# A quantised attention stage: second-half values kept as floats in four places, integer copies as 32-bit words, three small steps on ScalarE

### Which function is being tuned?

```python
q = (x @ Wq + bq).reshape(1, B * N, H, hd)
kv = (cond @ Wkv + bkv).reshape(1, -1, 2, H, hd)
k, v = (kv[:, :, 0], kv[:, :, 1])
q, k, v = (jnp.transpose(a, (0, 2, 1, 3)) for a in (q * scale, k, v))
q = _fq_sym(q, axis=-1)          # scale max|q|/127, rounded
k = _fq_sym(k, axis=-1)
v = _fq_sym(v, axis=2)           # one scale per head and dimension, over all keys
attn = jnp.einsum('bhqd,bhkd->bhqk', q, k)
attn = jax.nn.softmax(attn.astype(jnp.float32), axis=-1)
attn = _fq_unsigned(attn, axis=-1)   # scale max/255, rounded, 0 to 255
out = jnp.einsum('bhqk,bhkd->bhqd', attn, v)
```

### What was edited?

The second half's values are no longer scaled early, stored and reloaded. All sixteen parts (two halves of eight, 12 chunks each) go through four places as floats; GpSimd scales each into the fp16 values, and in the second half waits until tile 3's products have read the part that it replaces. The copies out of PSUM move pairs of fp16 integers as one 32-bit integer; of the twelve per tile, ScalarE takes seven (six before) and VectorE five (six before), except in the last tile, where VectorE takes all. The exponential's bias, the diagonal matrix of inverse sums and the output's scale move from VectorE to ScalarE. In the early stage the running maximum of the values is taken one tick later.

```diff
-        if n % QC == 2 and 0 <= n // QC - 1 < NG:
+        if n % QC == 3 and 0 <= n // QC - 1 < NG:
             values_top(n // QC - 1)
...
-OUT_ON_VECTOR = {1: (0,), 2: (1,), 4: (3,), 6: (5,), 8: (7,), 11: (11,)}
-OUT_ON_SCALAR = {2: (2,), 3: (4,), 4: (6,), 5: (8, 9, 10)}
-VPART, NEXTPART = 12, 8
+OUT_ON_VECTOR = {1: (0,), 4: (3,), 6: (5,), 8: (7,), 11: (11,)}
+OUT_ON_SCALAR = {1: (1,), 2: (2,), 3: (4,), 4: (6,), 5: (8, 9, 10)}
+VPART, VSLOTS = 12, 4
...
         @block.sync
-            for k in range(2, NVP):
-                sp.wait_ge(sem["qa_v_ready"], k - 1)
-                load_values(core, sp, 0, k)
-            for k in range(INSLOTS):
-                load_values(core, sp, 1, k, NEXTPART)
-            for k in range(NNEXT - INSLOTS):
-                store_next(k)
-                load_values(core, sp, 1, k + INSLOTS, NEXTPART)
+            def values(n):
+                if n >= VSLOTS:
+                    sp.wait_ge(sem["qa_v_ready"], n - VSLOTS + 1)
+                load_values(core, sp, n)
+
+            for n in range(2, NVP + VSLOTS):
+                values(n)
             for u in range(NU):
                 sp.wait_ge(sem["qa_maxed"], (TILES - 1) * NU + u + 1)
...
-                if u % 2 == 0 and u // 2 < INSLOTS:
-                    store_next(NNEXT - INSLOTS + u // 2)
-            for j in range(OUTSLOTS):
-                sp.wait_ge(next_stored[j], ...)
-            for k in range(NVP):
-                load_next(k)
+            for n in range(NVP + VSLOTS, HALVES * NVP):
+                values(n)
+            sp.wait_ge(sem["qa_v_ready"], HALVES * NVP)
...
         @block.gpsimd
+            for n in range(HALVES * NVP):
...
+                values_loaded(core, pool, n)
+                if half:
+                    pool.wait_ge(sem["qa_pv"], (TILES - 1) * NU + (c1 - 1) // UCH + 1)
+                last = pool.tensor_tensor(vh[:, c0:c0 + full, :], given[:, 0:full, :], spread(over, 1, full), ALU.mult)
...
         @block.tensor
-                if i == 0:
-                    pe.wait_ge(sem["qa_v_ready"], chunks(u)[-1] // VPART + 1)
-                if i == TILES:
-                    for k in range(chunks(u)[0] // VPART, chunks(u)[-1] // VPART + 1):
-                        pe.wait_ge(vh_loaded[k], 32 if k == NVP - 1 else 16)
+                if i % TILES == 0:
+                    pe.wait_ge(sem["qa_v_ready"], i // TILES * NVP + chunks(u)[-1] // VPART + 1)
...
         @block.vector
-                dve.scalar_tensor_tensor(bias[:, i % 2:i % 2 + 1], top[:, i % 2:i % 2 + 1], core.q_minus[:, i:i + 1],
-                                         core.lnb[0:TR, :], ALU.mult, ALU.add).then_inc(sem["qa_bias"], 1)
...
-                    ins = dve.tensor_copy(rT[:, n % TTSLOTS, :], pt[:, n % 2, 0:UCH * TR])
+                    ins = dve.tensor_copy(words(rT[:, n % TTSLOTS, :]), words(pt[:, n % 2, 0:UCH * TR]))
...
-            closing = {1: summed, 2: inverted, 3: diagonal, 6: own_products, 7: own_sum, 8: output}
+            closing = {1: summed, 2: inverted, 6: own_products, 7: own_sum}
...
         @block.scalar
                 if k == 0:
+                    act.wait_ge(sem["qa_top"], i + 1)
+                    if i >= 2:
+                        act.wait_ge(sem["qa_exped"], (i - 1) * NP)
+                    act.activation(bias[:, i % 2:i % 2 + 1], top[:, i % 2:i % 2 + 1], ACT.Identity, bias=core.lnb[0:TR, :],
+                                   scale=core.q_minus[:, i:i + 1]).then_inc(sem["qa_bias"], 1)
                     act.wait_ge(sem["qa_bias"], i + 1)
                     if i >= 2:
-                        act.wait_ge(sem["qa_dz"], i - 1)
+                        act.wait_ge(sem["qa_summed"], i - 1)
...
-                act.activation(rT[:, n % TTSLOTS, :], pt[:, n % 2, 0:UCH * TR], ACT.Copy)\
+                act.activation(words(rT[:, n % TTSLOTS, :]), words(pt[:, n % 2, 0:UCH * TR]), ACT.Copy)\
...
+            def diagonal(i):
+                act.wait_ge(sem["qa_inverted"], i + 1)
+                if i >= 1:
+                    act.wait_ge(sem["qa_zb"], i)
+                act.activation(dz[:, :], core.ident[0:TR, 0:TR], ACT.Copy, scale=over[:, :]).then_inc(sem["qa_dz"], 1)
+
+            def output(i):
+                half, q0 = i // TILES, i % TILES * QT
+                act.wait_ge(sem["qa_own_sum"], i + 1)
+                act.activation(core.oT[:, half, q0:q0 + QT], out_q[:, :], ACT.Copy, scale=v_col[:, half:half + 1])\
+                   .then_inc(sem["qa_out"], 1)
...
                     exps(i, k)
+                    if i and k == 1:
+                        diagonal(i - 1)
                     if i and k == 3:
                         sums_out(i - 1)
+                    if i and k == NP - 1:
+                        output(i - 1)
```

More of the change, by code:

```diff
@@ L906, in sync @@
                     sp.wait_ge(self.v_stored[b % 2], 32 * (b // 2 + 1))
-                load_values(core, sp, 0, k)
+                load_values(core, sp, k)
         if n == NTICK - 1:
@@ L1114, with load_values @@
 TSLOTS, RSLOTS, TTSLOTS = NP + 1, 3, 3
-OUT_ON_VECTOR = {1: (0,), 2: (1,), 4: (3,), 6: (5,), 8: (7,), 11: (11,)}
-OUT_ON_SCALAR = {2: (2,), 3: (4,), 4: (6,), 5: (8, 9, 10)}
-VPART, NEXTPART = 12, 8
[L1120 to L1131, removed]
+OUT_ON_VECTOR = {1: (0,), 4: (3,), 6: (5,), 8: (7,), 11: (11,)}
+OUT_ON_SCALAR = {1: (1,), 2: (2,), 3: (4,), 4: (6,), 5: (8, 9, 10)}
+VPART, VSLOTS = 12, 4
+NVP = -(-NKC // VPART)
+def load_values(core, sp, n):
+    half, k = divmod(n, NVP)
+    c0, c1 = k * VPART, min((k + 1) * VPART, NKC)
     full = min(c1, KEYS // KROW)
     dims = slice(half * 128, (half + 1) * 128)
-    n = len(core.values_in[part])
-    place, loaded = core.values_in[part][k % n], core.v_loaded[part][k % n]
+    place, loaded = core.values_in[n % VSLOTS], core.v_loaded[n % VSLOTS]
     src = core.dram["v"][c0 * KROW:full * KROW, dims].rearrange("(c p) d -> p c d", p=KROW)
@@ L1138, in load_values, with values_loaded @@
     if full < c1:
[L1139 to L1146, removed]
+        sp.dma_start(place[0:min(KROW, KEYS - full * KROW), full - c0, :], core.dram["v"][full * KROW:KEYS, dims]).then_inc(loaded, 16)
+def values_loaded(core, eng, n):
+    short = sum(m % NVP == NVP - 1 for m in range(n % VSLOTS, n + 1, VSLOTS))
+    eng.wait_ge(core.v_loaded[n % VSLOTS], 16 * (n // VSLOTS + 1 + short))
 def stage_quantised_attention(core):
@@ L1154, in stage_quantised_attention @@
     names = ("qa_scored", "qa_maxed", "qa_top", "qa_bias", "qa_exped", "qa_turned", "qa_even_out", "qa_odd_out", "qa_pv",
-             "qa_v_ready", "qa_summed", "qa_inverted", "qa_dz", "qa_zb", "qa_zb_out", "qa_own", "qa_own_sum", "qa_out", "qa_v_turned", "qa_v_top", "qa_v_scaled", "qa_v_spread", "qa_v_over", "qa_next_ready", "qa_rows")
+             "qa_v_ready", "qa_summed", "qa_inverted", "qa_dz", "qa_zb", "qa_zb_out", "qa_own", "qa_own_sum", "qa_out", "qa_v_turned", "qa_v_top", "qa_v_scaled", "qa_v_spread", "qa_v_over", "qa_rows")
     sem = {n: nc.alloc_semaphore(name=n) for n in names}
-    next_stored = [nc.alloc_semaphore(name=f"qa_next_stored{j}") for j in range(OUTSLOTS)]
-    vh_loaded = [nc.alloc_semaphore(name=f"qa_vh_loaded{j}") for j in range(NVP)]
     other_loaded = [nc.alloc_semaphore(name=f"qa_other_loaded{j}") for j in range(4)]
@@ L1162, in stage_quantised_attention @@
     chunks = lambda u: range(u * UCH, min((u + 1) * UCH, NKC))
+    words = lambda ap: ap.bitcast(mybir.dt.int32)
     with ExitStack() as st:
@@ L1186, in _ @@
         def _(sp):
[L1187 to L1205, removed]
-            sp.dma_start(same_head[:, :], dram["same_head"]).then_inc(sem["qa_rows"], 16)
-            for k in range(2, NVP):
-                sp.wait_ge(sem["qa_v_ready"], k - 1)
-                load_values(core, sp, 0, k)
-            for k in range(INSLOTS):
-                load_values(core, sp, 1, k, NEXTPART)
-            for k in range(NNEXT - INSLOTS):
-                store_next(k)
-                load_values(core, sp, 1, k + INSLOTS, NEXTPART)
+            sp.dma_start(same_head[:, :], dram["same_head"]).then_inc(sem["qa_rows"], 16)
+            def values(n):
[4 more added lines that the diff above has]
+                values(n)
             for u in range(NU):
@@ L1223, in _ @@
                 sp.dma_start(core.key_scale[0:TR, at], spread(dram["scales"][HH:H2, at], 0, QT)).then_inc(other_loaded[u % 4], 16)
-                if u % 2 == 0 and u // 2 < INSLOTS:
-                    store_next(NNEXT - INSLOTS + u // 2)
-            for j in range(OUTSLOTS):
-                sp.wait_ge(next_stored[j], 16 * (-(-(NNEXT - j) // OUTSLOTS) + (j == (NNEXT - 1) % OUTSLOTS)))
-            for k in range(NVP):
-                load_next(k)
+            for n in range(NVP + VSLOTS, HALVES * NVP):
+                values(n)
+            sp.wait_ge(sem["qa_v_ready"], HALVES * NVP)
             sp.dma_start(core.wp[:, :, :], dram["L2_wp"]).then_inc(signal(core, "pj_loaded").sem, 16)
@@ L1236, in _ @@
```

(44 more changed lines are left out.)

### What did one profiled run look like?

One profiled execution on the slowest core, in us unless ns is written; L12 is line 12 of the kernel. 1 busy time (PEld: TensorE's weight loads), 2 busy tenths in 40 slices (PEclk: granted clock), 3 DMA queues, 4 the chain that ended last, 5 costly groups with the idle time before them and its releaser, 6 DMA issues. The chain is left out here.

```text
span 625.7 us, 10010 instructions; the slowest of 8 cores (607.6 to 625.7 us)
## 1 busy us (share of the span) xinstructions
PE 514.3 (82%) x3570; PEld 359.4 (57%) x3570; DVE 465.8 (74%) x904; ACT 303.9 (49%) x498; POOL 190.9 (31%) x109
## 2 busy tenths in 40 slices
PE   2898899899989998349878679887789974999877
PEld 1465646566656665117655457666667631778744
DVE  3569856986899999698999349997568564688233
ACT  1235333433434544219988339999526465343212
POOL 0335423422545663277872000000033235000000
PEclk9999789999999999588999559998879997699989
DMA  8966333978547667458789999000140100970000
GB/s 221 285 210 181 93 108 95 318 247 303 168 120 216 199 190 216 116 156 209 220 249 230 213 242 313 8 1 2 58 157 1 68 1 1 314 278 2 1 1 5
DMA packets 69550, 94.05 MB, mean 150 GB/s; under 512 B 6264, under 2 KB 54911, under 8 KB 69244
## 3 DMA queue, kind: packets, MB, share of 16 engines
q1 hardware_dynamic: 69500, 93.40, 50.2%
HBM read 74.13 MB, written 19.26 MB: 149 GB/s over the span
## 5 line engine op out<-in xcount | busy, mean ns | idle before, releaser
L1079 PE MATMUL kv_ps<-kv_wp,kv_cp 128*125 128x512 f32 x576 | 153.5, 413 | 13.3 <-DVE kv_cp L925 11.9
L1079 PEld LDWEIGHTS kv_ps<-kv_wp,kv_cp 128*125 128x125 f32 x576 | 105.0, 191 | 42.7 <-issue 16.4
L1368 DVE CUSTOM_DVE_ANT_0 qa_t<-qa_ps,key_scale 112x1024 f32<-112x1024 f32 x96 | 111.6, 1190 | 19.9 <-PE qa_ps L1269 19.9
L1466 ACT ACTIVATE qa_r<-qa_t,qa_bias,q_scale 112x2048 f16<-112x2048 f32 (+1 forms) x48 | 98.3, 2048 | 21.4 <-DVE qa_bias L1379 21.4
L982 POOL TENSOR_TENSOR kv_cp<-kv_ct,kv_cp 128x1000 fp32r<-128x1000 f32 x23 | 54.4, 2365 | 91.0 <-ACT kv_cp L1011 91.0
L1269 PE MATMUL qa_ps<-key_int,q_block 128*112 128x512 bf16 x192 | 64.2, 420 | 19.0 <-DMA key_scale<-scales_dram 10.8
L1281 PEld LDWEIGHTS qa_pt<-qa_ident_h,qa_r 112*128 112x128 f16 x752 | 49.2, 106 | 44.9 <-ACT qa_r L1466 21.4
L1281 PE MATMUL qa_pt<-qa_ident_h,qa_r 112*128 112x112 f16 x752 | 58.9, 227 | 17.7 <-ACT qa_r L1466 13.1
L939 DVE TENSOR_TENSOR kv_kv<-kv_ps,kv_bias 125x512 f32<-125x512 f32 x96 | 63.7, 672 | 10.6 <-PE kv_ps L1079 10.0
L990 POOL TENSOR_TENSOR kv_k<-kv_kv,kv_rs 125x1024 f16<-125x1024 f32 x24 | 46.5, 1936 | 45.7 <-DVE kv_rs L962 45.7
L946 DVE TENSOR_TENSOR kv_vmax<-kv_vmax,kv_va 125x1024 f32<-125x1024 f32 x24 | 58.5, 2438 | 0.4 <-ACT kv_va L1018 0.4
(11 more groups left out here) (337 smaller groups left out, 846.7 us busy)
## 6 DMA issues: line engine op xcount, KB each, us to landing
kv_ct<-in_ctxT SPq DMA_DIRECT2D x24, 500.0 KB, 5.4
v_dram<-kv_kv SPq DMA_DIRECT2D x24, 448.0 KB
key_scale<-in_L1w SPq DMA_DIRECT2D x4, 1536.0 KB, 12.3
place<-v_dram SPq DMA_DIRECT2D x11, 512.0 KB, 6.2
place<-v_dram SPq DMA_DIRECT2D x7, 768.0 KB, 5.6
key_scale<-scales_dram SPq DMA_DIRECT2D x12, 437.5 KB
key_scale<-scales_dram SPq DMA_DIRECT2D x11, 448.0 KB
place<-in_L1w SPq DMA_DIRECT2D x2, 1536.0 KB, 16.7
```

Of the source, the lines that this page charges most:

```text
L1079: last = pe.matmul(self.ps[0:CH, m % KV_BANKS, :], self.cp[:, q % 2, x, k, c * CH:(c + 1) * CH], self.wp[:, y, k, :], start=((k, x, y) == ...
L1368: dve.tensor_tensor_reduce(out=t[:, piece % TSLOTS, at:at + m], in0=ps[:, n % 2, 0:m], in1=core.key_scale[0:TR, u * UNIT:u * UNIT + m], sc ...
L1466: act.activation(r[:, piece % RSLOTS, 0:m], t[:, piece % TSLOTS, 0:m], ACT.Exp, bias=bias[:, i % 2:i % 2 + 1], scale=core.q_scale[:, i:i + ...
```

### What were the times without the change?

| | us |
|---|---|
| three timed runs | 622.95, 623.97, 619.8 (median 622.95) |
| the profiled execution, its own time | 627.46 |
| its span on the slowest core (core 1) | 625.7 |
| spans of the 8 cores | 607.6 to 625.7 |
| busy over the span: TensorE, VectorE, ScalarE, GpSimd | 514.3, 465.8, 303.9, 190.9 |

### What was expected?

The prediction took VectorE to set the touched stage's pace while transfers keep up, with the fifth tile stalled on key scales. From 623 us it took 12 for the stall and 8 for VectorE's lighter tiles: 603 us, range 595 to 614.

### What happened to the run time?

Change in run time: -2.6%.

The changed kernel takes 606.41 us (median of 4 runs, 603.36 to 610.21) beside 623.46 us before (median of 4, 619.80 to 624.62): a ratio of 0.974 with a 95% interval of 0.970 to 0.979. It is 17 us faster. The profiled execution took 610.21 us and spans 608.4 us on its slowest core, core 6; the spans of the eight cores run from 599.6 to 608.4 us, before from 607.6 to 625.7.

The account below looks back on a forecast made before the run.

Parts of the forecast that it names:

- A stall of about 18 us, of which 12 go: Fifth tile waits about 18 us for second half's key scales; stream 5 us earlier, 1.7 MB (8 us) less ahead: 12 saved.
- The earliest start, put at 320.6 us: Before the fifth tile: key stream could begin once the fourth tile's first unit is scaled, near 320.6 us; issued at 325.59.
- VectorE loses 1.84 us per tile; I count 8: Six tiles outside the stall: VectorE sheds copy, bias, diagonal, output, 1.84 us per tile; 11 us at most, 8 with waits.
- The 0.51 and 0.49 us of the forecast: Per tile, time VectorE was to lose: the diagonal 0.51 us and the output 0.49 us.
- The bias, taken at 0.22 us: Per tile, time VectorE was to lose by giving up the bias: 0.22 us.
- 0.62 for the copy: Per tile, time VectorE was to lose by giving up one copy: 0.62 us.
- The copies: Copies from PSUM: halved words leave VectorE's at about 0.62 us; ScalarE's fall from 0.91 to an estimated 0.55 us.
- The strongest way to slower: Second half's values late for fifth tile's products, ScalarE's handoffs delay exponentials: end at 632 us; chance of slower 0.03.

### Why was the prediction right on the time and wrong on part of the way?

The forecast was 603 us (595 to 614); the kernel took 606.41 us against 623.46 us, so the direction and the size hold. The terms behind it were 12 us from the fifth tile's key loads and 8 us from less work on VectorE. Only the first stands, smaller than forecast on the mean of the cores, and a third was missed. That the sum came so near is in part luck: on the mean over the cores the fifth tile gave 5.1 us for the 12, the other tiles after the first 2.7 for the 8, and the early stage (4.1) and the rest of the kernel (1.6), which the forecast left out, filled most of the gap.

**The main cause.** The time comes from three things, two of which need each other. (1) With store and reload gone, the second half's keys and scales are loaded earlier (1.7 us after the third tile's bias in place of 3.4 to 6.6) and with less beside them: with the old value path alone put back into the changed kernel the fifth of the eight tiles took 34.2 us in place of 25.9 (means over eight cores) and the whole 620.12 us. (2) The exponential's bias is no longer on VectorE, where the new load order would have blocked it: with the bias, the diagonal and the output scale back on VectorE the kernel took 619.92 us, because the first bias, 0.22 us of work, took 12.8 to 13.9 us on seven of eight cores while GpSimd multiplied eight parts of values without a gap, and the second tile took 30.3 us in place of 20.0. With GpSimd's gaps put back (loads two parts ahead, not four) and the three steps still on VectorE it took 605.78 us. So the kernel before with the new value path alone gains nothing (626.78 us against 624.41), and the moved steps and copies without it gain nothing beyond the tick: the mean span was 610.3 us, and the mean span before, 616.6 us, less some 6 us for the tick (an estimate from the first tile's end) is 610.6. (3) The later tick of the early stage's running maximum, which then starts later under GpSimd's rounding or after it and waits less: with the tick alone put back the kernel took 615.13 us.

**"A stall of about 18 us, of which 12 go".** The forecast was that the fifth of the eight tiles waits for the second half's key scales, and that an earlier, less crowded load stream takes 12 us off that wait. The mechanism was right: this key stream started 1.7 us after the third tile's bias in place of 6.5 (core 1), and the wait that ended on a key scale load fell from 10.8 us (core 1 before) to 4.6 (core 6 after). (The earliest start, put at 320.6 us, was 320.9: the fourth tile's first scaling runs from 319.68 for 1.21 us.) The size was read from one core, the slowest: its fifth tile took 37.7 us, the mean of the eight 31.0. On the mean the tile lost 5.1 us, and 8.3 us against the changed kernel with the old value path, whose shorter third and fourth tiles are waited out at the key stream. On core 1 it was 10.4 us (37.7 to 27.3).

**"VectorE loses 1.84 us per tile; I count 8".** The forecast took a copy, the bias, the diagonal and the output scale off VectorE and valued six tiles at the sum of their times. This is the step that failed. The trace before would have told, in VectorE's groups on core 1. From 276 to 338 us, while GpSimd works:

```profile
L1432 DVE TENSOR_SCALAR attention_out<-qa_out_q,qa_v_col 128x14 f32<-128x14 f32 x2 | 2.5, 1270 | 0.0
L1413 DVE TENSOR_SCALAR qa_dz<-ident,qa_over 112x112 f32<-112x112 f32 x2 | 2.4, 1220 | 0.0
```

From 395 to 430 us, with GpSimd idle:

```profile
L1413 DVE TENSOR_SCALAR qa_dz<-ident,qa_over 112x112 f32<-112x112 f32 x2 | 0.5, 272 | 0.0
...
L1432 DVE TENSOR_SCALAR attention_out<-qa_out_q,qa_v_col 128x14 f32<-128x14 f32 x2 | 0.5, 228 | 0.0
```

The 0.51 and 0.49 us of the forecast are means over both kinds of tile: a step of a quarter of a microsecond, and about one of waiting for GpSimd. The bias, taken at 0.22 us, waited too: the first tile's ended with GpSimd's multiplications, at 279.85 us (core 1, before), and on six other cores it took 1.8 to 2.7 us.

```profile
276.40 3.45 DVE L1379 SCALAR_TENSOR_TENSOR qa_bias<-qa_top,q_minus,log_step 112x1 f32<-112x1 f32 x1
```

Where GpSimd is idle the change made tiles longer: the last two took 37.2 us in place of 35.9, though a copy and three steps had left VectorE. ScalarE had been nearly as full as VectorE. About two such tiles before (core 1) and after (core 6): window, its length, busy us (x instructions) of TensorE, its weight load, VectorE, ScalarE and GpSimd, granted clock, DMA share, GB/s:

```profile
395.00:430.00 35.00, 31.38 (x421) 23.35 (x419) 34.82 (x76) 34.38 (x38) 0.00 (x0) 1.00 0.01 2
...
381.00:417.00 36.00, 30.70 (x415) 23.25 (x414) 32.75 (x66) 32.52 (x45) 0.00 (x0) 1.00 0.15 55
```

Before, VectorE had 34.82 of 35 us and ScalarE 34.38; after, 32.75 and 32.52 of 36. Both are idle for more of the tile, and the tile is longer all the same, so neither engine's load by itself sets it any more. ScalarE's groups before, core 1, from 395 to 430 us:

```profile
L1466 ACT ACTIVATE qa_r<-qa_t,qa_bias,q_scale 112x2048 f16<-112x2048 f32 x10 | 20.9, 2088 | 1.1 <-DVE qa_bias L1379 1.1
L1474 ACT ACTIVATE qa_rT<-qa_pt 128x896 f16<-128x896 f16 x12 | 10.6, 906 | 0.0
```

After, core 6, from 381 to 417 us, the copies are cheaper, but the steps are there, each with a wait for VectorE in front:

```profile
L1425 ACT ACTIVATE qa_rT<-qa_pt 128x448 int32<-128x448 int32 x14 | 7.3, 536 | 1.7 <-PE qa_pt L1244 1.7
...
L1432 ACT ACTIVATE qa_dz<-ident,qa_over 112x112 f32<-112x112 f32 x2 | 0.8, 391 | 0.9 <-DVE qa_over L1365 0.9
...
L1410 ACT ACTIVATE qa_bias<-qa_top,log_step,q_minus 112x1 f32<-112x1 f32 x1 | 0.4, 387 | 0.7 <-DVE qa_top L1337 0.7
```

Such tiles take 18.6 us; with only the bias on ScalarE 17.9; with all three steps on VectorE 17.7. So the bias costs 0.2 us a tile on ScalarE and the other two 0.7; that the waits in front of them are the reason is read from these rows, and no run shows it by itself. The new copies give 0.2 us a tile: with the steps on VectorE such tiles take 18.0 us with the old copies and 17.7 with the new ones, where the forecast had 0.62 for the copy. The 4.2 us that tiles 3 and 4 did give come from small steps no longer waiting for GpSimd: with the new value path alone (GpSimd idle there, steps on VectorE) they take 18.0 us each, and with the steps moved but the old value path (GpSimd at work) 18.8 and 18.6.

The Trainium skill's page "SBUF — State Buffer", section "Who interferes with whom", says that a VectorE instruction with two SBUF inputs contends with a GpSimd instruction that reads SBUF, that one in a two-port mode contends with GpSimd too, and that whichever issued second fully blocks. The trace agrees on who is hit: bias, diagonal and output waited, while the scaling, with one of its inputs in PSUM, took 1213 ns in both stretches. The same page of the Trainium skill says that the holder keeps the ports for "the whole instruction". Here the measurement goes further: with the new value path and the bias on VectorE (two kernels, 16 core records) the bias waited through about four multiplications, 12.8 to 13.9 us, on 14 records, and slipped in after one (3.5 us) on two. Why it did so there stays open.

**The copies.** The forecast left the time of VectorE's copy at 0.62 us and put ScalarE's at 0.55; they measured 620 and 538 ns. The Trainium skill's page "VectorE: DVE Perf Modes", section "Why PSUM operands drop a tier", says that an operand in PSUM caps a VectorE instruction at the mode for two 16-bit elements a cycle, and at one a cycle for fp32. The equal times of 896 halves (617 ns) and 448 words (620 ns) agree with that, if the 32-bit integers go as fp32 does.

**Not priced: the tick.** The forecast did not speak of the early stage, where the change takes the running maximum of the values one tick later. The maximum's 2.4 us for 1024 floats stood on the page before and was the sign; the trace before has 1.2 us for a reduction of as many (and for the 16 of 192 maxima that met GpSimd idle). The tick is worth 4 to 9 us: the first tile ends 4.1 us earlier than before and 6.1 us earlier than with the tick alone put back, and the medians differ by 8.7 us.

**"The strongest way to slower".** It named late values for the fifth tile's products. GpSimd did wait there (4.1 to 4.9 us for a value load on the eight cores), but the tile was shorter than before. What could have made the change useless was in the second tile, and it was the moved bias that kept it away.

**Open.** The rest of the kernel, after the stage's last scaling, took 1.6 us less on the mean; no run isolates it. The split between the early start of the key stream and the bytes taken out of its way was not tried. Nor was the kernel before with the changed copies alone; their 0.2 us a tile is a difference of two kernels that also differ in the tick.

### What carries over to other kernels?

Before an engine's work is counted, split its groups by what runs beside them: an instruction of 14 columns that takes 1.27 us on the mean in one stretch and 0.23 us in another is mostly a wait, and removing it is worth what it waits, in that stretch only. Loading further ahead can make another engine's run gapless, and a short step on the critical path that must share its ports then waits for the whole run; either leave gaps or put the step on an engine that doesn't share them. And where two engines feed each other and are 99% and 98% full, a moved step is not only its own time: here both engines ended less full (91% and 90%) and the tile took 18.6 us in place of 18.0, so count the handoffs that a move adds.

### What did the runs show of the hardware that was not expected?

- A VectorE instruction of 112 numbers, 0.22 us by itself, took 12.8 to 13.9 us beside GpSimd on 14 of 16 core records, and ended within 0.02 us of the end of a run of multiplications of 3.4 us each that followed one another without a gap. With gaps of 1.6 to 2.1 us after every second one (core 0) it took 2.2 us, and 2.2 to 3.4 us on the eight cores.
- The same contention with equals: a maximum over 125x1024 floats, both inputs in SBUF, took 2.63 us when it started 0.38 us into a GpSimd instruction of 1.94 us, and on the mean 2438 ns against 1560 ns one tick later. Each of the 174 that started under that instruction in the kernel before ended 1.07 to 1.09 us after it; 16 that met GpSimd idle took 1.22 us.
- ScalarE's copy out of PSUM goes by the element, not by the byte: 896 fp16 took 909 ns, the same bytes as 448 int32 took 538 ns; VectorE's took 617 and 620 ns.
- In the fifth tile's stall of the kernel before (core 1) TensorE's granted clock was 0.51 from 345 to 360 us (1.2 GHz, the lower level; TensorE busy 10.20 of 15 us) and 1.00 (2.4 GHz) from 315 to 330 and from 380 to 395 us; in the 12.7 us behind the blocked bias, with TensorE busy 0.86 us, it was 0.50.
